# Graph layer with gather: list keys and in-degrees computed elsewhere, five lists to a window, gathered rows in single tiles

### What does this kernel compute?

```python
# x (6250, 256) f32; src, dst (200000,) int32, sorted by dst; W1, W2 (256, 256)
out_deg = maximum(segment_sum(ones, src), 1)
in_cnt  = segment_sum(ones, dst)
t1  = x @ W1
msg = t1[src] + (x[src] * x[dst]) @ W2
msg = msg / (sqrt(out_deg[src]) * sqrt(out_deg[dst]))[:, None]
agg = segment_sum(msg, dst)
e = leaky_relu(where(in_cnt > 0, t1 + agg, 0) + b, 0.01)
e = e / maximum(norm(e), 1e-12)
out = layernorm(x + e)
```

### What was edited?

- First phase: `list_keys` no longer subtracts and clamps the list starts on VectorE; the start is subtracted by a second matmul into the same PSUM tile when the lists are turned (`turn_lists`), and the tables keep unclamped keys in bf16. `list_masks`, `edges_met` and the in-degree matmuls leave the first phase. ScalarE counts the edges met by three activations with an accumulator. `list_keys` stands before group 22 instead of 16. Of 98 groups 59 instead of 58 are VectorE's, 28 instead of 24 GpSimd's, 11 instead of 16 ScalarE's alone. x is split in nine chunks, of 2, then 6 blocks, and of 5 at the end, instead of eight of 4, 7 and fewer.
- Second phase: a window takes five lists (10 nodes) instead of four, so a block has 13 slots instead of 16, the last one with four lists; the slots of groups and end steps are set anew. Each gather tile is a ring entry of its own, 12 of them, instead of 7 pairs, and is waited for and freed by itself. Masks are made on VectorE for two blocks at a time, beside the end steps, and summed on TensorE in two one-column matmuls a block (`list_masks`, `weights`, `in_degrees`). Two small tiles share space with others (`low_sum` with `uv`, `squares` with `gb`).
- Host: the span table holds dst as float32 bits.

```diff
...
-UNIT = 2
-RING = 7
+UNIT = 1
+RING = 12
...
-FIRST_SLOT = 17
-SLOTS_A_GROUP = (79, 10)
+FIRST_SLOT = 14
+SLOTS_A_GROUP = (127, 20)
...
-LISTS_W = 4
+LISTS_W = 5
...
-X_CHUNKS = ((0, 4), (4, 11), (11, 18), (18, 25), (25, 32), (32, 39), (39, 45), (45, 49))
+X_CHUNKS = ((0, 2), (2, 8), (8, 14), (14, 20), (20, 26), (26, 32), (32, 38), (38, 44), (44, 49))
...
-LATER_TURNS = 'VGVSVGVVGVSGVVGV'
+LATER_TURNS = 'VGVGVVGVSVGVGVGV'
 TABLES_AT = 8
-KEYS_AT = 16
+KEYS_AT = 22
 TURN_STEP = 2
-LAST_SOONER = 3
+LAST_SOONER = 2
...
-    WN = LISTS_W * LIST_N
     WT = LISTS_W
-    WB = P // WN
+    LISTS_B = P // LIST_N
+    WB = -(-LISTS_B // WT)
     HT2 = HOT_WINDOWS * WT
-    BATCHES = BD * WB // HOT_WINDOWS
-    LISTS_B = WB * WT
+    BATCHES = -(-BD * WB // HOT_WINDOWS)
...
-        tab = sb("tab", [P, 2, TAB], F16)
+        tab = sb("tab", [P, 2, TAB], BF16)
+        tab_g = sb("tab_g", [P, GSETS * P], BF16)
+        steps_at = sb("steps_at", [P, 2, LIST_N], BF16)
...
+                    nc.gpsimd.memset(minus_b[:, :], -1.0)
+                    nc.gpsimd.memset(ident_b[:, :], 0.0)
                     nc.gpsimd.memset(differ[:, :], 0.0)
...
 
                     nc.gpsimd.affine_select(out=ident[:, :], in_=ident[:, :], compare_op=ALU.not_equal, fill=1.0,
                                             base=0, pattern=[[-1, P]], channel_multiplier=1).then_inc(s_const, 1)
+                    nc.gpsimd.affine_select(out=ident_b[:, :], in_=ident_b[:, :], compare_op=ALU.not_equal,
+                                            fill=float(BLOCKS), base=0, pattern=[[-1, P]], channel_multiplier=1
+                                            ).then_inc(s_const, 1)
...
-                    nc.vector.tensor_copy(thr[:, :], thr_i[:, :])
+                    nc.vector.tensor_scalar(thr[:, :], thr_i[:, :], -1.0, None, ALU.mult)
...
                         nc.vector.tensor_single_scalar(wbits[:, 0, :, :], wedge[:, GSETS:, 0, :], P - 1, ALU.bitwise_and)
-                        nc.vector.tensor_single_scalar(wbits[:, 1, :, :], wedge[:, GSETS:, 0, :], 7, ALU.arith_shift_right)
-                        link(nc.vector.tensor_tensor(wkey[:, :, 1, :], wedge[:, :, 1, :],
-                                                     thr[:, :].unsqueeze(2).to_broadcast([P, SETS, P]), ALU.subtract))
+                        link(nc.vector.tensor_single_scalar(wbits[:, 1, :, :], wedge[:, GSETS:, 0, :], 7,
+                                                            ALU.arith_shift_right))
                         nc.vector.sem_inc(s_lowbits, 1)
-                        link(nc.vector.tensor_scalar(wkey[:, :, 1, :], wkey[:, :, 1, :], -1.0, float(LIST_N),
-                                                     ALU.max, ALU.min))
                         nc.vector.scalar_tensor_tensor(out=wkey[:, GSETS:, 1, :], in0=wkey[:, GSETS:, 1, :],
                                                        scalar=float(BLOCKS), in1=wbits[:, 1, :, :],
                                                        op0=ALU.mult, op1=ALU.add).then_inc(s_wkey, 1)
-
-                    def list_masks():
-
-                        dve.wait_ge(s_wtc, len(list_batches))
-                        for at, keys, step in ((slice(0, GSETS * P), tab_g[:, :], 1.0),
...
-                            dve.wait_ge(s_mask, i + 1)
-                            nc.vector.scalar_tensor_tensor(out=masks[:, at, 0], in0=keys, scalar=0.0, in1=masks[:, at, 1],
...
-                            dve.wait_ge(s_mask, i + 3)
-                            last = nc.vector.scalar_tensor_tensor(out=masks[:, at, 1], in0=keys, scalar=LIST_N * step,
-                                                                  in1=masks[:, at, 1], op0=ALU.is_lt, op1=ALU.mult)
-                        last.then_inc(s_masks, 1)
...
-                        link(nc.vector.tensor_single_scalar(mine[:, :], dst_f[:, 0:GROUPS * TILES], float(ND0), ALU.is_lt))
-                        link(nc.vector.scalar_tensor_tensor(out=met[:, :], in0=rel[:, 0:GROUPS * TILES, 0], scalar=0.0,
-                                                            in1=mine[:, :], op0=ALU.is_ge, op1=ALU.mult))
-                        link(nc.vector.scalar_tensor_tensor(out=mine[:, :], in0=rel[:, 0:GROUPS * TILES, 0],
-                                                            scalar=float(W), in1=met[:, :], op0=ALU.is_lt, op1=ALU.mult))
-                        link(nc.vector.reduce_sum(met_sum[:, :], mine[:, :], axis=AX_X))
...
                     for g in range(HIST_GROUPS):
                         if g == TABLES_AT:
@@ -439,9 +416,6 @@
                         if g == KEYS_AT:
                             list_keys()
                         factor_hots(g)
-                    list_masks()
-                    edges_met()
-
...
-                        if c == 0:
-                            dve.wait_ge(s_indeg, 1)
...
-                        if c == 4:
-                            in_degrees()
                     last_part(CHUNKS - 1)
-                    flag()
...
+                    act.wait_ge(s_tables, 1)
+                    act.wait_ge(s_limits, 1)
+                    nc.scalar.activation(offset[:, :], rel[:, 0:GROUPS * TILES, 0], ACT.Square, bias=limits[:, 0:1]
+                                         ).then_inc(s_square, 1)
+                    nc.scalar.activation(side[:, :], dst_f[:, 0:GROUPS * TILES], ACT.Sign, scale=-1.0,
+                                         bias=limits[:, 2:3], accum_out=met[:, 0:1]).then_inc(s_met, 1)
+                    act.wait_ge(s_square, 1)
+                    act.wait_ge(s_met, 1)
+                    nc.scalar.activation(side[:, :], offset[:, :], ACT.Sign, scale=-1.0, bias=limits[:, 1:2],
+                                         accum_out=met[:, 1:2]).then_inc(s_met, 1)
...
-                            last = nc.tensor.transpose(wt_ps[:, b % 2, i * P:(i + 1) * P],
-                                                       wkey[:, s + i, 1 - k, :], ident[:, :])
+                            into = wt_ps[:, b % 2, i * P:(i + 1) * P]
+                            if k == 1:
+                                last = nc.tensor.transpose(into, wkey[:, s + i, 0, :], ident[:, :])
+                            else:
+                                nc.tensor.matmul(into, wkey[:, s + i, 1, :], ident[:, :] if s >= GSETS else ident_b[:, :],
+                                                 start=True, stop=False)
+                                last = nc.tensor.matmul(into, thr[:, s + i:s + i + 1].to_broadcast([P, P]), ident_b[:, :],
+                                                        start=False, stop=True)
...
-                    pe.wait_ge(s_masks, 1)
-                    for b in range(BLOCKS):
-                        last = nc.tensor.matmul(in_ps[:, b:b + 1],
-                                                masks[:, b * LISTS_B:(b + 1) * LISTS_B, :].rearrange("p l i -> p (l i)"),
-                                                ones_b[:, :], start=True, stop=True)
-                    last.then_inc(s_indeg, 1)
-                    pe.wait_ge(s_insum, 1)
-                    nc.tensor.matmul(in_ps[0:1, P:P + 1], in_edges[:, :], ones_f[:, :],
-                                     start=True, stop=True).then_inc(s_inall, 1)
-
...
-            pairs = sb2("pairs", [P, PAIR_RING, 2, HT2, 2], F16)
-            lo_hot = sb2("lo_hot", [P, HOT_RING, HT2, P], F16)
-            key_hot = sb2("key_hot", [P, HOT_RING, HT2, LKEYS], F16)
-
+            pairs = sb2("pairs", [P, PAIR_RING, 2, HT2, 2], BF16)
+            lo_hot = sb2("lo_hot", [P, HOT_RING, HT2, P], BF16)
+            key_hot = sb2("key_hot", [P, HOT_RING, HT2, LKEYS], BF16)
+
+            masks = sb2("masks", [P, 2, 2, LISTS_B, LIST_N], BF16)
+            tally = sb2("tally", [P, 3], F32)
...
             xb = sb2("xb", [P, 2, D], F32)
-            low_sum = sb2("low_sum", [P, D], F32)
             uv = sb2("uv", [P, 2, D], F32)
+            low_sum = uv[:, 0, :]
             uvT = sb2("uvT", [P, 2 * H, P], F32)
             emb = sb2("emb", [P, 2, D], F32)
-            squares = sb2("squares", [P, D], BF16)
+            squares = gb[:, 0, :].bitcast(BF16)
...
+
+            def lists_of(u):
+                c, i = divmod(min(u, WINDOWS), WB)
+                return c * LISTS_B + i * WT
+
+            def batch_lists(Q):
+                return lists_of(Q * HOT_WINDOWS), lists_of((Q + 1) * HOT_WINDOWS)
+
...
+            EMBED_AFTER = 9
...
-                        slots[g] = at + SUMS_AFTER + 2
+                        slots[g] = at + SUMS_AFTER + 2 + at % HOT_WINDOWS
...
+            couples = sorted((end_of[k, b], k, tuple(range(b, min(b + 2, count))))
+                             for k, count in ((0, BG), (DENSE, BD)) for b in range(0, count, 2))
+            assert all(at >= i for i, (at, _, _) in enumerate(couples))
+            TALLY = len(couples)
+            FLAG = TALLY + 1
...
-                        nc.scalar.copy(pairs[:, Q % PAIR_RING, :, :, :],
```

(167 more changed lines are left out.)

### Where does the old version spend its time?

One profiled execution on the slowest core, in us unless ns is written; L12 is line 12 of the kernel. 1 busy time (PEld: TensorE's weight loads), 2 busy tenths in 40 slices (PEclk: granted clock), 3 DMA queues, 4 the chain that ended last, 5 costly groups with the idle time before them and its releaser, 6 DMA issues.

```text
span 966.5 us, 24106 instructions
## 1 busy us (share of the span) xinstructions
PE 778.7 (81%) x9235; PEld 639.3 (66%) x9235; DVE 741.5 (77%) x1557; ACT 520.7 (54%) x1453; POOL 614.8 (64%) x590
## 2 busy tenths in 40 slices
PE   2416565000799999999999999999999999999992
PEld 2315555000577887878788787888888888888781
DVE  9698999799557777777686877878687777787752
ACT  5839999684445454454444544545444554454431
POOL 3765996000777777776777777777777777777600
PEclk9997755555789999999999999999999999999997
DMA  9500000046556656565566656656656656565500
GB/s 314 157 5 2 2 2 1 16 161 224 149 159 171 174 164 179 158 178 164 167 179 174 185 169 176 174 166 174 175 167 177 172 169 172 169 181 161 167 28 16
DMA packets 62426, 137.73 MB, mean 143 GB/s; under 512 B 10630, under 2 KB 36292, under 8 KB 62308
## 3 DMA queue, kind: packets, MB, share of 16 engines
q0 software_dynamic: 34480, 105.55, 38.9%
q1 hardware_dynamic: 27828, 30.60, 9.6%
HBM read 120.07 MB, written 16.03 MB: 141 GB/s over the span
## 4 chain that ended last, share of the span: by engine, by line
PE 67%; DVE 12%; ACT 9%; issue 4%; POOL 3%; DMA 3%; DVEq 0%; POOLq 0%; SPq 0%
PE g_ps L957 38%; PE emb_ps L991 9%; PE win_ps L944 9%; PE grp_ps L927 8%; ACT lo_step L536 4%; ACT lo_hotp L530 3%; POOL words L285 2%; PE uvT_ps L979 2%; DVE stage L481 1%; DVE rest L475 1%; DMA y_rows<-y_parts,idx_tab 1%; DVE yp L462 1%; POOL y_rows L812 1%; DVE hi_hot L359 1%; DVE starts_below L331 1%
## 5 line engine op out<-in xcount | busy, mean ns | idle before, releaser
L812 POOL DMA_INDIRECT y_rows<-y_parts,idx_tab x520 | 496.8, 955 | 178.1 <-issue 137.7
L957 PE MATMUL g_ps<-yp,counts 128*128 128x512 f32 x1617 | 443.6, 410 | 0.0
L845 ACT CAST counts<-win_ps 128x392 fp32r<-128x392 f32 x528 | 230.8, 489 | 305.8 <-PE win_ps L944 299.5
L957 PEld LDWEIGHTS g_ps<-yp,counts 128*128 128x128 f32 x1617 | 287.8, 191 | 48.1
L1057 DVE TENSOR_TENSOR key_hot<-iota_w,pairs 128x784 f16<-128x784 f16 x264 | 148.3, 562 | 154.0 <-PE win_ps L944 151.5
L1057 DVE TENSOR_TENSOR lo_hot<-iota_w,pairs 128x1024 f16<-128x1024 f16 x264 | 179.5, 680 | 0.0
L944 PE MATMUL win_ps<-key_hot,lo_hot 128*128 128x98 f16 x2112 | 143.2, 211 | 24.4 <-DVE lo_hot L1057 22.1
L944 PEld LDWEIGHTS win_ps<-key_hot,lo_hot 128*128 128x128 f16 x2112 | 111.1, 99 | 64.2 <-DVE lo_hot L1057 33.0
L301 POOL TENSOR_TENSOR lo_hotp<-iota_half,lo 128x2048 bf16<-128x2048 bf16 x24 | 89.2, 3746 | 23.1 <-PE step_ps L618 23.0
L991 PE MATMUL emb_ps<-w_sb,uvT 128*128 128x256 f32 x392 | 97.2, 391 | 4.2 <-ACT uvT L872 4.2
L927 PEld LDWEIGHTS grp_ps<-hot,y_rows 128*128 128x128 bf16 x3120 | 86.8, 96 | 18.3 <-issue 8.7
(11 more groups left out here) (141 smaller groups left out, 702.9 us busy)
## 6 DMA issues: line engine op xcount, KB each, us to landing
y_rows<-y_parts,idx_tab POOLq DMA_INDIRECT x520
y_parts<-stage SPq DMA_DIRECT2D x5, 1344.0 KB, 5.1
xs<-in_x_dram SPq DMA_DIRECT2D x1, 6144.0 KB
xb<-in_x_dram SPq DMA_DIRECT2D x48, 128.0 KB
out_dram<-emb SPq DMA_DIRECT2D x48, 128.0 KB, 3.0
y_parts<-stage SPq DMA_DIRECT2D x2, 768.0 KB, 4.3
y_parts<-stage SPq DMA_DIRECT2D x1, 1152.0 KB, 4.6
src_i<-in_src_t_dram SPq DMA_DIRECT2D x1, 784.0 KB, 4.7
```

Of the source, the lines that this page charges most:

```text
L812: nc.gpsimd.indirect_dma_start(out=y_rows[:, k % RING, t, :], out_offset=None, in_=y_dram[:, :], in_offset=bass.IndirectOffsetOnAxis(ap=id ...
L845: nc.scalar.copy(counts[:, c % 2, :, i * WN:(i + 1) * WN], win_ps[:, i % 2, 0:KEYS].rearrange("p (d s) -> p s d", s=BLOCKS)).then_inc(s_cn ...
L957: last = nc.tensor.matmul(g_ps[:, c % 2, :], counts[:, c % 2, s, :], yp[:, s, :], start=(s == 0), stop=(s == BLOCKS - 1))
```

### How long did it take before?

| | us |
|---|---|
| median of 3 runs | 967.7 (967.41 to 967.95) |
| the profiled execution's own time | 968.31 |
| its span | 966.5 |

### What did the forecast say?

VectorE, ScalarE and GpSimd together were taken to bound the first phase, TensorE the second. 967.7 - 17 (first phase) + 9 (mask matmuls) - 2 (fewer windows) gave about 957.5 us, between 947 and 967.

### Did it help?

The edit cost 3.7% of the run time.

The changed kernel takes 1004.27 us (997.55 to 1005.41) against 967.83 us: slower, ratio 1.037 with a 95% interval of 1.032 to 1.041. The profiled execution of the changed kernel took 997.55 us, the shortest of its executions (the others took 1004.0 to 1005.8) and 6.7 us under the median, so its rows show somewhat less than the whole loss.

What follows compares the result with a forecast made beforehand.

Steps and rivals of the forecast that it cites:

- The bound of the first phase: From 100 to 140 us VectorE, ScalarE and GpSimd together set the end, so time taken there comes through whole.
- 7 from the masks and sums: First phase, VectorE: 12.4 us between last group and reciprocal go, about 5 us come back as a chain they had hidden.
- 8 from the subtraction and clamp: First phase, VectorE: of 10.1 us removed perhaps 8 remain, since nearly full GpSimd gets four more groups.
- 2 from the smaller first chunk of x and the in-degree steps that go: Before the second phase: splitting starts about 1 us sooner, and in-degree steps among the chunks go, about 1 us more.
- The mask matmuls: Second phase, TensorE: 98 mask matmuls at the 96 ns of a bf16 weight load add 9 us.
- 9 us more and 2 us less: Second phase, TensorE: mask matmuls add 9 us; a fifth fewer windows saves only some waits, perhaps 2 us.
- The prediction's own way to a slower time: Second phase: single-tile waits add 0.12 us, GpSimd becomes the bound, gathers take 26 us longer, about 977 us; slower 0.15.

### Why was the prediction wrong?

The main cause of the loss is where the new slot formula puts the groups of the second phase. A group uses 8 tiles of gathered rows; GpSimd gathers them ahead into a ring of 12, and the formula says at which slot of the program each group comes. With the two settings of this formula alone changed, so that groups come every 6 or 8 slots instead of every 4 to 14, the kernel took 943.0 us instead of 1004.3 us, with everything else of the change in it, and TensorE's waits for gathered rows fell from 37.0 to 4.2 us. That it is the uneven distances, and not the mean pace (which this edit slowed from 6.34 to 6.5 slots a group), is argued from the trace and from the runs with other rings below, not shown by a run of its own.

- The bound of the first phase, and its gain, were right. The forecast was that 17 us would come off before the second phase: 7 from the masks and sums, 8 from the subtraction and clamp, 2 from the smaller first chunk of x and the in-degree steps that go. The first window came 18.5 us sooner (239.40 to 220.91 us): 13.6 us up to the reciprocal, where 15 were forecast, and 4.9 us in the splitting of x, where 2 were.
- The mask matmuls were mis-sized. They were put at 96 ns each, 98 of them, 9 us. In the chain of the kernel with even distances four of them take 0.08 to 0.10 us, so all 98 take about 2 us by estimate:

```profile
300.65 0.10 PE emb_ps L976 x4
...
321.87 0.08 PE emb_ps L976 x4
```

- The step that failed is that the second phase would change only by work that TensorE gains or loses, 9 us more and 2 us less. Because TensorE was full in the old trace, the sum put its waits for gathered rows at nothing, and had no term for the new slot numbers or for the ring of 12 tiles instead of 14. In their place the second phase of the changed kernel took 47.8 us more, with 37.0 us of waits for rows where there had been 6.9. The old trace also showed how little room there was: the prediction had a gather at 1.22 us and TensorE asking for one every 1.29 us on average. The 1.22 us were low, as their 0.27 us of issue is a mean over gathers of which some waited for TensorE instead; back to back a gather starts every 1.25 us. At the new mean pace one is asked for every 1.26 us, by an estimate from the 1.59 us that a slot took with even distances. An average rate that just suffices holds only if the demand is even, or if the buffer is long enough for the longest lull. The new formula pressed groups down to 4 slots apart and left lulls of up to 14. In a lull GpSimd fills 12 tiles and stops, up to 9.7 us at a time; this time is not made up, because in the bunch that follows it gives one group per 10 us and TensorE wants them faster, once 6.2 us apart.
- The prediction's own way to a slower time, a wait for each single tile that slows GpSimd to 1.34 us a gather, is not what happened: within a burst the gathers still start every 1.25 us, with 0.30 us of issue, as before. That its time of 977 us lies on the right side was luck.
- The ring is the second half of the cause. With one tile more (13) the kernel took 992.5 us, with two fewer (10) 1043.9 us, the slots unchanged. Both rings had the same groups at the same slots, while a tile more would save little, one gather of 1.25 us, if the gathers were merely too slow on average. With even distances 12 tiles suffice; with windows of four lists and the old slots, which are mostly 8 apart, the kernel took 961.3 us with 15.1 us of waits for rows.
- Even without the bunching the forecast of 957.5 us (its terms add up to 957.7) would have missed: 943.0 us lies below its range of 947 to 967. The second phase was to grow by 7 us (9 for the masks, less 2) and was 7.4 us shorter with even distances (719.7 us against 727.1).

The loss is larger than the waits. Between the spans of the profiled executions of the changed kernel and of the one with even distances lie 54.8 us (995.8 and 941.0); 32.8 of them are waits for rows (37.0 and 4.2), and 20.3 are longer busy time of TensorE (799.5 and 779.2 us) on as many matmuls. Part of this is the clock. By stretch in the changed kernel, during and after the group that waited (us, then busy us of TensorE's matmuls and weight loads, VectorE, ScalarE and GpSimd, granted clock, DMA share, GB/s):

```profile
870.00:872.00 2.00, 0.50 (x15) 0.32 (x11) 0.00 (x0) 0.00 (x0) 1.46 (x2) 1.00 0.85 246
872.00:874.00 2.00, 0.95 (x22) 0.85 (x23) 0.00 (x0) 0.04 (x1) 1.63 (x2) 0.97 0.63 172
874.00:876.00 2.00, 2.00 (x9) 1.62 (x7) 0.67 (x1) 1.12 (x3) 1.39 (x3) 0.50 0.54 169
```

TensorE was busy 0.50 and 0.95 of 2 us while it waited, and in the next 2 us, with work in full, it had a granted clock of 0.50, its lower level of 1.2 GHz. Four of the large products, the same instruction ahead of the waits and behind them:

```profile
866.90 1.19 PE L940 MATMUL g_ps<-yp,counts 128*128 128x512 f32 x4
...
874.05 2.06 PE L940 MATMUL g_ps<-yp,counts 128*128 128x512 f32 x4
```

They took 2.06 us instead of 1.19. The Trainium skill, page "TensorE: Matmul & The Clock Gate", section "HAM oscillation — how this bites in real kernels", says that waits for DMA between bursts of matmuls let the clock drop, so that each burst starts slow; the trace agrees, with 0.50 right behind this wait. How the 20.3 us divide between the clock and drawn-out groups was not measured.

Two things stay open. Whether the uneven slots would do harm with the 14 tiles of before was not tried; with 13 the kernel was still about 24 us above the one before. And why the second phase with even distances is 7.4 us shorter than before the change was not taken apart; about half of it is time in which TensorE is busy, 693.8 us against 697.5 from the first window on, and the rest time in which it is idle.

### What carries over to other kernels?

When a prefetching engine runs at nearly the rate at which its data are used (here one gather every 1.25 us against one use every 1.29, and about 1.26 after the change), write down the distances between uses, not their mean, and compare the shortest with the supply and the longest with the depth of the ring. A change of a schedule's unit (16 slots to 13) with rules in absolute slots beside it (even slots, six slots kept free) can bunch these uses, and two lines of the wait table together show it: the producer waits for the consumer and the consumer for the producer, both more than before. Once TensorE waits, count its lower clock on top.

### What was not expected of the hardware?

The one-column matmuls, with a 128x128 bf16 weight load each, cost about 22 ns each in the chain, although each is recorded with 163 to 169 ns and its weight load with 95 to 98 ns; the recorded durations overlap and can't be added up as time on the path. And waits of 1.54 and 1.01 us within one group, with TensorE busy 1.45 of 4 us, were followed by 2 us at a granted clock of 0.50 and 2 us at 0.68 (874 to 878 us).
